# One test ahead of all overflow tiles, and a reordered routing stage, in a gated attention and mixture-of-experts block

### What does this kernel compute?

```python
# x (4,256,256), ctx_512 (4,256,64); E = 8 experts, F = 1024, top 2
x = x + tanh(g_xattn) * xattn(layernorm(x), ctx_512, W_k, b_k, ln_gamma, ln_beta)
x = x + tanh(g_ffn) * ffn(layernorm(x), gate_w, gate_b, w1, b1, w2, b2)

def xattn(p, k_v, ...):
    kv = k_v @ W_k.T + b_k
    sim = (p @ kv) @ kv.T * 256 ** -0.5
    sim = (sim - mean) * rsqrt(var + 1e-6) * ln_gamma + ln_beta
    return softmax(sim)

def ffn(x, ...):                       # x: 1024 rows of 256
    probs = softmax(x @ gate_w + gate_b)
    weights, selected = top_k(probs, 2); weights /= sum(weights)
    h = gelu(x @ w1[e] + b1[e]);  y = h @ w2[e] + b2[e]
    return sum over the two selected experts of weight * y
```

### What does the change do?

One test of the packed tile counts, whether any expert has four or more tiles, now stands around the whole last loop on ScalarE, GpSimd, VectorE and TensorE. TensorE ranks the second half ahead of the placement of the first. The rows of the second norm are written by ScalarE (scale and shift) and not by GpSimd. The bias split moves up on GpSimd, the clearing of its target moves down. VectorE builds the last second-choice column itself. The semaphore that lets VectorE start its low parts is raised by a GpSimd instruction behind the first two gathers, and the order of the low parts and of the idle products changes.

```diff
+        def more_tiles(eng, counts):
+            full = sum(12 << (4 * i) for i in range(E // 2))
+            return eng.snap((counts[0] & full) + (counts[1] & full), min_val=0, max_val=2 * full)
...
-        b2_rest = negbeta[0:E, :]
+        b2_rest = xg_all[0:E, 0, 0:D]
...
# ScalarE
+            def normed(b):
+                act.wait_ge(shift_ok, b + 1)
+                for i in range(HB * b, HB * b + HB):
+                    nc.scalar.activation(xn[:, i, :], xs[:, i, :], ACT.Identity, bias=shift[:, i:i + 1],
+                                         scale=rstd[:, 2, i:i + 1]).then_inc(xn2_ok, 1)
...
                 for i in GROUPS[k]:            # second_columns
+                    if i == TT - 1:
+                        continue
...
+            normed(0)
             second_columns(0)
+            normed(1)
+            second_exp(1)
+            normed(2)
+            normed(3)
+            second_columns(1)
             high_part(0, 0)
-            second_exp(1)
-            second_columns(1)
             high_part(0, 1)
...
# GpSimd
-            def normed(b):
                 pool.wait_ge(rstd3_ok, b + 1)
-                for i in range(HB * b, HB * b + HB):
-                    pg.tensor_scalar(xn[:, i, :], xs[:, i, :], mneg[:, 2, i:i + 1], rstd[:, 2, i:i + 1],
-                                     ALU.add, ALU.mult).then_inc(xn2_ok, 1)
+                pg.tensor_tensor(shift[:, t], mneg[:, 2, t], rstd[:, 2, t], ALU.mult).then_inc(shift_ok, 1)
...
             sim_deviation(0)
+            split_b2()
             sim_deviation(1)
             sim_deviation(2)
             row_deviation(0)
             sim_deviation(3)
             row_deviation(1)
-            normed(0)
-            normed(1)
-            clear_b2()
             row_deviation(2)
-            normed(2)
             row_deviation(3)
             weights(0)
-            normed(3)
             weights(1)
-            split_b2()
+            clear_b2()
...
             gather_pair(0)
-            pool.sem_inc(gathers_sent, 1)
+            pg.memset(one[:, :], 1.0).then_inc(gathers_sent, 1)
             gather_pair(1)
...
# VectorE
-                        if c == 0:
+                        if c == 0 or i == TT - 1:
                             v.tensor_scalar(atcol[:, i * KTOP + c, :], ...)
...
             dve.wait_ge(gathers_sent, 1)
-            for i in range(2):
-                for half in range(2):
-                    low_part(i, half)
+            low_part(0, 0)
+            low_part(0, 1)
+            low_part(1, 0)
             dve.wait_ge(rows_out, 16 * B)
             token_low(0)
+            low_part(1, 1)
+            low_part(2, 0)
             counts = tile_counts(dve)
             for e in range(E):
                 due = splits_due(e)
                 split_pair(e)
                 if e == 0:
-                    for half in range(2):
-                        low_part(2, half)
+                    low_part(2, 1)
...
# TensorE
             logits(3)
-            keep_warm(10)
+            keep_warm(50)
+            ranks(1)
             place(0)
-            keep_warm(24)
-            ranks(1)
-            keep_warm(16)
             place(1)
             keep_warm(40)
             pe.wait_ge(tiles_ok, 1)
             counts = tile_counts(pe)
-            keep_warm(76)
+            keep_warm(86)
...
# TensorE; the same on ScalarE, GpSimd and VectorE
-            for e in range(E):
-                tiles_e = tiles_of(pe, counts, e)
-                with pe.If(tiles_e > PEEL):
-                    with pe.Fori(PEEL, JT) as j:
-                        with pe.If(tiles_e > j):
-                            another_tile(e)
+            with pe.If(more_tiles(pe, counts) > 0):
+                for e in range(E):
+                    tiles_e = tiles_of(pe, counts, e)
+                    with pe.If(tiles_e > PEEL):
+                        with pe.Fori(PEEL, JT) as j:
+                            with pe.If(tiles_e > j):
+                                another_tile(e)
```

More of the change, by code:

```diff
@@ L109, in gated_block @@
         mneg = sb("mneg", [P, 3, TT], F32)
+        shift = sb("shift", [P, TT], F32)
         epsx = sb("epsx", [P, TT], F32)
@@ L228, in gated_block @@
         rstd3_ok = sem("rstd3_ok")
+        shift_ok = sem("shift_ok")
         xn2_ok = sem("xn2_ok")
@@ L629, in _ @@
             act.reg_mov(tile, 0)
-            for e in range(E):
[L631 to L634, removed]
-                            another_tile(e)
+            with act.If(more_tiles(act, counts) > 0):
+                for e in range(E):
+                    tiles_e = tiles_of(act, counts, e)
+                    with act.If(tiles_e > PEEL):
+                        with act.Fori(PEEL, JT) as j:
+                            with act.If(tiles_e > j):
+                                another_tile(e)
         @block.gpsimd
@@ L747, in _ @@
             pool.wait_ge(comb_out, 32)
+            pool.wait_ge(b2_split, 1)
             pool.wait_ge(meta_ok, 1)
@@ L807, in _ @@
             pool.reg_mov(tile, 0)
[L808 to L827, removed]
@@ new lines, in _ @@
+            with pool.If(more_tiles(pool, counts) > 0):
+                for e in range(E):
+                    tiles_e = tiles_of(pool, counts, e)
+                    with pool.If(tiles_e > PEEL):
+                        with pool.Fori(PEEL, JT) as j:
+                            with pool.If(tiles_e > j):
+                                pool.wait_ge(x3lo_ok, E)
+                                pg.tensor_copy(gidx[:, :], ids[:, bass.ds(j + e * JT, 1)]).then_inc(more_idx, 1)
+                                pool.wait_ge(more_idx, 1)
+                                pool.indirect_dma_start(
+                                    out=xg3, out_offset=None, in_=xn_rows,
+                                    in_offset=bass.IndirectOffsetOnAxis(gidx[:, :].bitcast(U32), 0)).then_inc(more_in, 16)
+                                pool.sem_clear(more_idx)
+                                pool.wait_ge(more_ysb, 1)
+                                pool.sem_clear(more_ysb)
+                                pool.indirect_dma_start(
+                                    out=out, out_offset=bass.IndirectOffsetOnAxis(gidx[:, :].bitcast(U32), 0), in_=ysb3,
+                                    in_offset=None, compute_op=ALU.add).then_inc(more_added, 16)
+                                pool.reg_add(tile, tile, 16)
+                                pool.wait_ge(more_added, pool.snap(tile, min_val=16, max_val=16 * E * JT))
+                                pool.sem_inc(more_done, 1)
@@ L1137, in _ @@
             dve.reg_mov(tile, 0)
[L1138 to L1143, removed]
+            with dve.If(more_tiles(dve, counts) > 0):
+                for e in range(E):
+                    tiles_e = tiles_of(dve, counts, e)
+                    with dve.If(tiles_e > PEEL):
+                        with dve.Fori(PEEL, JT) as j:
+                            with dve.If(tiles_e > j):
+                                another_tile(e)
         @block.tensor
@@ L1286, in place @@
                         pe.wait_ge(atrow_ok, t + 1)
-                        pe.wait_ge(second_col_ok if c else atcol_ok, i + 1)
+                        if c == 0 or i == TT - 1:
+                            pe.wait_ge(atcol_ok, i + c + 1)
+                        else:
+                            pe.wait_ge(second_col_ok, i + 1)
                         keep_warm(4)
```

### Where does the old version spend its time?

How to read it: one execution, slowest core, us unless ns; L and a number is a source line. 1 busy time by engine, 2 the same in 40 slices (tenths; PEclk the granted TensorE clock), 3 DMA queues, 4 the chain that set the end, 5 groups by cost and what they waited for, 6 DMA issues and landing times.

```text
span 191.3 us, 4690 instructions
## 1 busy us (share of the span) xinstructions
PE 165.3 (86%) x1681; PEld 144.1 (75%) x1681; DVE 125.5 (66%) x319; ACT 107.7 (56%) x255; POOL 92.1 (48%) x103
## 2 busy tenths in 40 slices
PE   6899989896879987989999999999999999989000
PEld 6766578795878876879899879899879988878000
DVE  2175789868752999928989928989928983920000
ACT  2347686666923865548777548777548846520000
POOL 4001148877485005066568557578557007544600
PEclk9999999879999999999999999999999999999855
DMA  6899711720189149564869866969773205325310
GB/s 153 171 273 374 258 57 63 258 70 8 34 266 313 34 147 302 169 160 93 267 174 263 235 180 123 255 189 256 219 190 63 31 0 57 60 32 63 42 27 3
DMA packets 25446, 28.38 MB, mean 148 GB/s; under 512 B 4962, under 2 KB 20546, under 8 KB 25410
## 3 DMA queue, kind: packets, MB, share of 16 engines
q1 hardware_dynamic: 19538, 21.09, 34.9%
q0 software_dynamic: 4464, 6.26, 18.4%
q10 hardware_dynamic: 1408, 0.54, 1.8%
HBM read 21.67 MB, written 6.21 MB: 146 GB/s over the span
## 4 chain that ended last, share of the span: by engine, by line
PE 48%; DVE 21%; ACT 13%; issue 7%; DMA 3%; POOL 1%; DVEq 0%; ACTq 0%; POOLq 0%
PE bank L1380 16%; PE bank L1369 11%; DVE wlo L991 10%; PE bank L1153 7%; ACT whi L479 6%; ACT shared L541 4%; DMA xg<-xn_rows,ids 3%; DVE xs L1073 2%; PE bank L1193 2%; PE bank L1205 2%; PE bank L1252 2%; PE bank L1182 1%; ACT sim L565 1%; PE bank L1169 1%; PE bank L1375 1%
## 5 line engine op out<-in xcount | busy, mean ns | idle before, releaser
L541 ACT ACTIVATE shared<-bank,b_sb 128x256 f32<-128x256 f32 (+1 forms) x96 | 35.9, 440 | 23.4 <-DVE kv L1073 9.1
L778 POOL DMA_INDIRECT out_rows<-sim,ids x16 | 27.3, 1705 | 36.8 <-ACT sim L565 28.9
L991 DVE SCALAR_TENSOR_TENSOR wlo<-stage,whi 128x1024 f16<-128x1024 f32 x32 | 37.5, 1220 | 4.1 <-ACT whi L479 3.7
L1153 PE MATMUL bank<-ones 128*128 128x128 bf16 x385 | 29.2, 234 | 3.8 <-POOL ident L650 1.7
L479 ACT ACTIVATE whi<-stage 128x1024 f16<-128x1024 f32 x32 | 32.0, 1053 | 0.0
L1153 PEld LDWEIGHTS bank<-ones 128*128 128x128 bf16 x385 | 25.7, 107 | 7.2 <-issue 3.6
L759 POOL DMA_INDIRECT xg<-xn_rows,ids x16 | 19.8, 1235 | 9.0 <-issue 4.3
L1380 PE MATMUL bank<-whi,xn 128*128 128x256 f16 x128 | 22.1, 273 | 0.0
L1380 PE MATMUL bank<-whi,xs 128*128 128x256 f16 x128 | 22.0, 273 | 0.0
L767 POOL DMA_INDIRECT ctx_sb<-xn_rows,ids x8 | 12.2, 1531 | 15.1 <-DVE neggamma L1065 12.9
L1369 PE MATMUL bank<-xhi,whi 128*128 128x256 f16 x64 | 17.5, 273 | 0.4 <-DVE xlo L1053 0.4
(11 more groups left out here) (173 smaller groups left out, 375.0 us busy)
## 6 DMA issues: line engine op xcount, KB each, us to landing
stage<-in_L_ffn_w SPq DMA_DIRECT2D x64, 256.0 KB, 4.7
xs<-in_x SPq DMA_DIRECT2D x4, 256.0 KB, 7.2
out_rows<-xs SPq DMA_DIRECT2D x4, 256.0 KB, 2.5
xn_rows<-xn SPq DMA_DIRECT2D x4, 256.0 KB, 2.5
xn_rows<-xg SPq DMA_DIRECT2D x1, 528.0 KB, 8.3
out_rows<-xg SPq DMA_DIRECT2D x1, 512.0 KB, 9.6
out_rows<-sim,ids POOLq DMA_INDIRECT x23, 4.3
ctx_sb<-in_ctx ACTq DMA_DIRECT2D x1, 256.0 KB, 4.0
```

The costliest lines, as they stand in the source:

```text
L541: return nc.scalar.activation(dst, src, ACT.Gelu_apprx_tanh, bias=b1_sb[:, e * FC + f:e * FC + f + 1], scale=1.0 / (X_SCALE * W_SCALE))
L778: pool.indirect_dma_start(out=out, out_offset=rows_of(e * JT + t), in_=ysb[:, t, :], in_offset=None, compute_op=ALU.add).then_inc(added, 16)
L991: v.scalar_tensor_tensor(out=wlo[:, e, which, r], in0=w_stage(i)[:, r], scalar=W_SCALE, in1=whi[:, e, which, r], op0=ALU.mult, op1=ALU.sub ...
L1153: pe.matmul(bank[3][:, 0:P], ones[:, :], ones[:, :], start=True, stop=True)
```

### What were the times without the change?

| | |
|---|---|
| time, median of 3 runs | 193.83 us (192.81 to 195.83) |
| profiled execution | 193.2 us, span 191.3 us |
| TensorE busy | 165.3 us (86%) |
| VectorE, ScalarE, GpSimd busy | 125.5, 107.7, 92.1 us |
| granted TensorE clock, mean | 0.963 |
| DMA | 28.38 MB, mean 148 GB/s |

### What was expected?

The prediction took the tail's jumps, the routing chain and the first gather as bounds in turn; 7.3 us from the tail plus 3.5 us to the first product made 10.8 us off 193.8, so 183.0 us, range 179.5 to 186.5.

### Faster or slower?

Change in run time: -3.8%.

The changed kernel takes 186.04 us (median; 184.94 to 186.86) where the kernel before took 194.83 us over all its runs here (192.81 to 196.38). The ratio is 0.962, 95% interval 0.952 to 0.972; it is taken over fast runs alone, without the two longest of the kernel before (195.83 and 196.38 us), and so lies nearer to 1 than the quotient of the two medians. The profiled execution takes 185.71 us, its span 183.9 us; TensorE is busy for 162.9 us of it (89%). The time is faster, as forecast, and lies in the upper end of the range given; the forecast gain of 10.8 us is larger than what came: 7.4 us between the two profiled spans and by the ratio, 8.8 us between the medians.

The account below looks back on a forecast made before the run.

Parts of the forecast that it names:

- the loop: Loop behind the first product: mostly TensorE's own work, so the 3.5 us gained ahead of it carries through.
- the price of the tail: End of the kernel: with one jump on TensorE the last scatter is the floor, end at 184 instead of 191.3, 7.3 us less.
- the way to the first product: Routing and first gather together, net of the extra low part: first product about 3.5 us sooner than 59.31 us.
- The way to the other side: Tail gives only 1 us, ScalarE's norms delay rows 2 us and hold the gather: 194.5 us; slower given 0.01.
- The second ranking ahead of the first placement: Routing: VectorE idles 1.82 us until the second ranking; with the ranking first, about 1.5 us of that goes.
- Moving the bias split: Routing: row tile pair took 0.82 us during GpSimd's bias split, 0.41 to 0.42 elsewhere; moving it out gives 0.7 us.
- The weights' store: Ahead of the gather: ids come 2.4 us earlier, the store lands at nearly the same moment, so 2.1 us counted.
- The gather: First gather, 1.91 us beside VectorE's low parts: holding these back until both gathers are issued gives about 2 us.
- The extra low part ahead of the loop: One more low part (1.2 us) ahead of the first hidden split, 0.6 us of it charged against the gain.

### Why was the prediction right in direction and too large?

**The main cause of the gain, and of its size: TensorE's jumps, down to GpSimd's drain.** The kernel before ended when TensorE had jumped over eight unrolled bodies: the last jump ran from 187.8 to 190.9 us, and its closing drain (each engine's wait at the end of the program until it has nothing under way) came at 191.0 us. With one jump the end is set by GpSimd's drain. From the last copy of results to the end the traces have 14.37 us before and 9.87 us after, so the tail gives 4.5 of the 7.4 us between the two spans. With the one test on TensorE alone, and nothing else changed, the tail was 8.24 us, GpSimd's drain ended last, and the kernel took 0.9765 of the time before (0.9677 to 0.9854). The whole change took 0.962 (0.952 to 0.972). These intervals overlap, and the five runs with the one test alone lie between 186.0 and 190.0 us, so the times do not say how much the other parts add. The traces do: counted from the same start, the first product comes 2.2 us sooner than before, and the loop behind it takes 0.2 us longer.

**The step that failed: the price of the tail.** The prediction took 7.3 us off the tail, because it let the span end 1 us behind the last bytes of the last scatter, at 184 us of the old trace. The traces give 4.5 us. The mechanism was right: the jumps went, and the last scatter is the next floor. What was mis-sized is what lies behind the scatter. In the trace before, the scatter's bytes ended at 183.6 us, and GpSimd's closing drain ended 2.4 us later, at 186.0 us; that was there to be read. TensorE's drain ended at 191.1 us, so by that trace removing jumps could give 5.1 us. In all six traces in which the drain follows a scatter still under way, it ended 2.3 to 2.6 us behind the scatter's last bytes. The 0.6 us between 5.1 and 4.5 lie within what one execution differs from the next: in these traces the drain's end came 8.0 to 9.6 us behind the start of the last copy (9.0 before, 9.6 after, 8.0 with the test on TensorE alone), mostly because the scatter's bytes took between 3.4 and 4.7 us from the start of its instruction. Two runs show that the drain has a price of its own. With the last expert's scatters left out the span fell by another 4.9 us, to 179.0 us, and the drain still took 3.8 us. With a wait for the landing put in, the scatter had landed by 3.8 us after its start, and the drain took 4.0 us more with none of GpSimd's transfers in flight. The prediction had the landing and left out the drain. Why it takes so long is open.

One more row was misread, which did not enter the sum. The prediction had the span end about 2 us behind the last jump's end, which fits a jump of the median, 1.5 us. The last jump took 3.1 us and ended 0.4 us ahead of the span's end.

**The whole shortfall.** Of 10.8 us forecast and 7.4 us measured between the spans, the tail gave 2.8 us less than counted, the way to the first product 1.3 us less (2.2 for 3.5), the loop 0.2 us less, and the start of the span, which the change does not touch, gave 0.9 us that nobody had counted: luck that hid part of the miss. The way to the other side that the prediction named (an end that hangs on something behind the jumps, and rows that come too late and hold the gather) came true in both halves, each in part.

The Trainium skill ("Runtime: NRT & Kernel Launch", section "Instruction fetch mechanics") says that a taken branch to a target outside the window already fetched has to wait for a fetch. The traces agree: four of TensorE's eight jumps took 2.7 to 3.6 us, and 0.3 to 0.6 us behind the start of each a transfer of 16 KB began on one of the two queues that carry instructions; the other four took 0.2 to 0.3 us. The one jump over all bodies took 3.79 us with one such transfer, and the jumps of the other engines about 0.05 us.

**The second ranking ahead of the first placement: right mechanism, smaller size.** The prediction counted 1.5 us. From the start of VectorE's last step for the mask to its second ranking it took 2.00 us before and 0.72 us after, 1.28 us less. But in the trace before, TensorE's granted clock was 0.89 and 0.69 of 2.4 GHz from 34 to 42 us, so part of it at the level of 1.2 GHz. In the run with only TensorE's test changed, the same routing code at a full clock had 1.15 us there. Against that the reordering is worth 0.4 us. The clock fell also in a run of the changed kernel in which only the flag that starts VectorE's low parts was put back (0.88 and 0.70 in the same windows), so its fall is not what the change removed. TensorE was busy for 3.4 of the 4 us ahead of it in every one of these traces, whether or not it fell; why it fell is open.

**Moving the bias split: the gain was given back on the spot.** The prediction counted 0.7 us, because the split slowed VectorE's one-hot tiles; it then took both parts together as 2.4 us, where 1.5 and 0.7 make 2.2. The split went, but the clearing of its target, a memset of 0.95 us on GpSimd, now lies in the same stretch, and under it a column tile took 1.12 us instead of 0.29 and a pair of row tiles 0.98 instead of 0.41. The building of the second half's tiles took 3.05 us, before 3.16, with one column more.

**The weights' store: counted at 0.3 us, it cost 1.65 us.** The row numbers came 1.7 us sooner from the same start, or 1.2 us by the comparison at a full clock, and the gather was then held until 48.1 us, 1.7 us behind them, by the landing of the weights' store, which stood behind five stores of 256 KB. With the rows made by GpSimd again the gather started at 47.72 us, right behind the row numbers. With ScalarE's rows but the stores of the residual rows sent ahead of those of the normed rows it started at 48.11 us. So the rows' lateness is the cause, and the crowding of stores a part of it, some 0.7 us. Neither run's time is told apart from the change's, since other things held the first product meanwhile: with the rows by GpSimd it came only 0.1 us sooner, because TensorE's warm-up products stood ahead of the transposes.

**The gather: right.** The prediction counted 2 us for holding VectorE's low parts back, and the stretch from the first gather to the first transposes fell by 2.45 us. With the flag put back to where it was, raised as soon as GpSimd has passed the gathers on, it was 7.59 us again. Even so TensorE did not take the rows at once: the gather's bytes ended 4.0 us behind its start (6.7 before), and TensorE's idle products, which the change raises from 76 to 86, ran on without a gap to the transposes at 4.58 us. The extra low part ahead of the loop was charged 0.6 us; the stretch from the transposes to the first product grew by 0.38 us and the loop by 0.18 us, which no run takes apart.

**What is not the change's.** 0.92 us of the 7.4 us between the spans come from the start: the first transposes of the context began at 6.50 us before and 5.58 us after, and at 6.48 us in a run of the changed kernel with only that flag put back.

### What carries over to other kernels?

Before pricing a shorter tail, read when each engine's own end comes in the trace at hand: the second-latest of them caps the gain, give or take what it varies by from one execution to the next (up to 1.6 us here). It stood at 186.0 us, plainly written. A median over jumps that are either short or long prices none of them: read them one by one. Where work is moved off a contended engine, look at what moves into the gap: here a memset and a burst of stores took back most of what the moves gave. A gain on a chain counts only as far as the next releaser, so list for each consumer all that it waits for, idle warm-up work included.

### What did the runs show of the hardware that was not expected?

- GpSimd's closing drain takes 3.8 to 4.0 us even when every transfer of GpSimd has been waited for (two runs), and behind a scatter still under way it ends 2.3 to 2.6 us after the scatter's last bytes (six traces). Other engines' drains took at most 0.13 us. Why is open.
- A memset on GpSimd that reads nothing stretched VectorE's float16 tiles: 1.12 us for one of 0.29 us. The Trainium skill ("SBUF — State Buffer", section "SBUF: two separate sides") says that VectorE in its two-port modes and GpSimd exclude each other for a whole instruction; the trace agrees, with 43.12 + 0.95 = 44.07 us as the memset's end and 44.11 us as the column tile's. That tile had begun at 42.99 us, under the GpSimd instruction ahead of the memset; in the run with the wait for the landing one began 0.2 us behind the memset's start and took 0.88 us, to 0.08 us behind its end. That these tiles ran in a two-port mode is not shown.
- The second of a pair's gather instructions on GpSimd took 0.95 us while VectorE was idle and 1.89 to 1.91 us beside VectorE's low parts.
- Jumps of one kind on TensorE were either short (0.2 to 0.3 us) or long (2.7 to 3.8 us), each long one with a transfer of 16 KB on the same instruction queue.
